# Attention with post-norm on eight cores: where the value products stand behind side work

**Profile.** The page is one execution under the profiler, slowest core; times in us unless marked ns, Lnnn a source line. Parts: engine busy times, 40 slices in busy tenths (PEclk is TensorE's granted clock), DMA queues, the critical chain, the costliest instruction groups (busy, mean ns, idle before and its releaser), DMA issues. The chain is left out here.

```text
span 2711.4 us, 46672 instructions; the slowest of 8 cores (2687.9 to 2711.4 us)
## 1 busy us (share of the span) xinstructions
PE 2378.8 (88%) x17032; PEld 1034.8 (38%) x17032; DVE 983.8 (36%) x2279; ACT 2265.1 (84%) x1964; POOL 405.7 (15%) x402
## 2 busy tenths in 40 slices
PE   5989999999999999999889989998999888745777
PEld 2333433343434433443334334433443334322333
DVE  3663343333433333433343324332433100016563
ACT  2439989999999998999899999999999999963444
POOL 1111111001110011111110111011101000015553
PEclk9999999999999999999999999999999999977899
DMA  7978278213332332133323333333332200021211
GB/s 198 254 212 196 52 161 220 82 67 114 110 93 84 110 109 59 71 101 103 106 100 116 113 71 112 110 115 63 113 113 77 36 5 5 5 101 62 94 63 62
DMA packets 78754, 273.63 MB, mean 101 GB/s; under 512 B 24516, under 2 KB 26820, under 8 KB 57670
## 3 DMA queue, kind: packets, MB, share of 16 engines
q1 hardware_dynamic: 48246, 223.26, 24.1%
q0 software_dynamic: 30288, 47.39, 9.6%
HBM read 250.50 MB, written 46.34 MB: 109 GB/s over the span
## 5 line engine op out<-in xcount | busy, mean ns | idle before, releaser
L1057 ACT ACTIVATE pt_sb<-ps_s,mhat_sb 128x1024 bf16<-128x1024 f32 (+1 forms) x1643 | 2055.3, 1332 | 137.4 <-PE ps_s L894 117.4
L909 PE MATMUL ps_x<-pt_sb,v_sb 64*65 64x512 bf16 x4096 | 1191.0, 381 | 12.8 <-DVE ctxT L1078 11.4
L909 PE MATMUL ps_y<-pt_sb,v_sb 64*65 64x512 bf16 x4096 | 1167.1, 381 | 5.9 <-DVE ctxT L1078 5.9
L894 PE MATMUL ps_s<-qd,kd 64*128 64x512 bf16 x4096 | 868.0, 378 | 153.8 <-ACT pt_sb L1057 151.3
L909 PEld LDWEIGHTS ps_y<-pt_sb,v_sb 64*65 64x65 bf16 x4096 | 404.1, 108 | 336.0 <-issue 154.3
L909 PEld LDWEIGHTS ps_x<-pt_sb,v_sb 64*65 64x65 bf16 x4096 | 414.5, 108 | 148.5 <-issue 66.0
L894 PEld LDWEIGHTS ps_s<-qd,kd 64*128 64x128 bf16 x4096 | 254.2, 95 | 500.6 <-issue 373.4
L853 POOL TENSOR_TENSOR ksq<-kpre 128x512 bf16<-128x512 bf16 x112 | 115.6, 1037 | 1251.1 <-PE ps_j L961 678.5
L1100 DVE TENSOR_SCALAR kpre<-ps_j,bk_sb 128x512 bf16<-128x512 f32 x112 | 84.0, 750 | 489.4 <-PE ps_j L934 489.4
L934 PE MATMUL ps_j<-xb,wk_sb 128*128 128x512 bf16 x896 | 233.9, 384 | 6.1 <-DMA wq_sb<-wq 5.0
L1076 DVE COPY ctxT<-ps_x 65x512 f32<-65x512 f32 x64 | 44.0, 687 | 375.9 <-PE ps_x L909 246.4
(11 more groups left out here) (146 smaller groups left out, 1551.5 us busy)
## 6 DMA issues: line engine op xcount, KB each, us to landing
xb<-xT_spill SPq DMA_DIRECT2D x96, 1024.0 KB, 5.2
xf<-x_t SPq DMA_DIRECT2D x32, 1024.0 KB, 11.7
cs_sb<-cs SPq DMA_DIRECT2D x128, 256.0 KB, 2.7
xT_spill<-xb SPq DMA_DIRECT2D x16, 1024.0 KB, 10.2
xb<-x_t POOLq DMA_DIRECT2D x13, 1024.0 KB, 12.8
v_sb<-v_spill SPq DMA_DIRECT2D x6, 2080.0 KB, 8.8
v_spill<-vsb POOLq DMA_DIRECT2D x16, 520.0 KB, 5.7
ctx_spill<-ctxn POOLq DMA_DIRECT2D x32, 256.0 KB, 2.8
```

The costliest lines, as they stand in the source:

```text
L894: return pe.matmul(ps_s[:, bank * 512:(bank + 1) * 512], kd[hp % 2][h][row:row + 64, (w // 2) * 128:(w // 2 + 1) * 128], qd[hp % 2][h][row ...
L909: r = pe.matmul((ps_x, ps_y)[half][0:65, :], v4[half * 64:half * 64 + 64, hp % 2, v_at(c), h * 65:h * 65 + 65], pt_sb[half * 64:half * 64 ...
L1057: act.activation(pt_sb[:, (u % 15) * 512:(u % 15 + k) * 512], ps_s[:, (u % 5) * 512:(u % 5 + k) * 512], AF.Exp, bias=mhat_sb[:, hp:hp + 1] ...
```

**Starting point.**

| what | value |
|---|---|
| time, median of 3 | 2715.23 us |
| the profiled execution's own time | 2713.03 us |
| span of its slowest core | 2711.4 us |
| PE (TensorE matmul) busy | 2378.8 us, 88% |
| ACT (ScalarE) busy | 2265.1 us, 84% |
| exponentials (L1057, ACT) | x1643, 2055.3 us busy, 137.4 us idle before, 117.4 of it for PE's scores (L894) |
| scores (L894, PE) | x4096, 153.8 us idle before, 151.3 of it for ACT's exponentials |
| values (L909, PE), ps_x and ps_y | x4096 each, 12.8 and 5.9 us idle before |

**Computes.**

```
x: [2, 8192, 1024], 16 heads of 64
q, k, v = x @ Wq + bq, x @ Wk + bk, x @ Wv + bv;  q, k = rope(q), rope(k)
ctx = softmax(q @ k.T / 8) @ v               # all 8192 keys, no mask
x = layernorm(x + ctx)
xr, xk = mix of x and the row before it (mu_r, mu_k)
out = layernorm(x + sigmoid(xr @ W_r.T) * (square(relu(xk @ W_k.T)) @ W_v.T))
```

**Modification.** A set MOVED is made of the two-bank groups that carry side work. Their values due are put ahead of those of the next group, so that in the program order the side work is followed by the scores of three banks and then by the values of five units. Groups that end a segment (64 units, one head and 512 queries), or follow two behind its end, keep their order. Where an odd number of half-height matmuls stands ahead of side work, one value half is still taken early. Nothing is computed in another way.

```diff
+    MOVED = set()
+    for g in range(len(GROUPS) - 1):
+        hp, t = slot_of(g) or (0, -1)
+        if t in PLAN[hp] and all(g not in (last_values(v // KC), last_values(v // KC - 1) + 2)
+                                 for v in VALUES[g]):
+            VALUES[g + 1] = VALUES[g] + VALUES[g + 1]
+            VALUES[g] = []
+            MOVED.add(g)
...
+            due = [[], []]
             halves = 0
...
-                last = (u + k - 1) % 2
-                due = [(v, half) for v in VALUES[g] for half in (1 - last, last)]
+                for half in range(2):
+                    due[half] += VALUES[g]
+
+                half = 1 - (u + k - 1) % 2
                 if slot_of(g) is not None and slot_of(g)[1] in PLAN[u // UPH]:
-                    if due and halves % 2 == 1:
-
-                        value_half(*due.pop(0))
+                    if halves % 2 == 1 and (due[half] or g in MOVED):
+
+                        if not due[half]:
+                            early = VALUES[g + 1].pop(0)
+                            due = [[early], [early]]
+                        value_half(due[half].pop(0), half)
...
-                for v, half in due:
-                    value_half(v, half)
-                    halves += 1
+                if not VALUES[g]:
+                    continue
+                while due[0] or due[1]:
+                    if due[half]:
+                        value_half(due[half].pop(0), half)
+                        halves += 1
+                    half = 1 - half
```

**Estimate beforehand.** ScalarE and TensorE were taken to limit the kernel in turns, TensorE when side work falls in. Late pairs 23 us plus early pairs 19 us make 42, less a few at segment ends: 39 us faster, 2676 us, range 2652 to 2708.

**After the run.** Change in run time: +0.7%.

The changed kernel takes 2732.99 us (median of 12) against 2715.62 us, a ratio of 1.007 with a 95% interval of 1.0047 to 1.0094.

A forecast was written before the change was run, and what follows sets the result against it.

The forecast's parts named there:

- Segment ends keep the old order and cost a few us of the gain: At segment ends, which keep the old order, a few us come off the 42 us, leaving 39 us.
- Moving the three-bank scores ahead of the values buys slack: At runs of side work, three-bank scores no longer wait 0.45 us for values; about 0.35 us more TensorE lag is absorbed.
- The size of that gain, 42 us: Over early and late pairs together, the slack was to save 42 us, before a few us lost at segment ends.
- The forecast slack of 0.35 us per run: Per run of side work: 0.45 us less a brief wait for the exponential that frees the banks, about 0.35 us.
- The late pairs: Late pairs, short side-work runs: about 10 of 13.3 us stall per 350 us goes, 23 us over some 820 us.
- The early pairs: Early pairs, bound by TensorE: 21 waits give back 0.3 us each, about 6 us per 350 us, 19 us in all.
- No matmul less and no change between kinds of matmuls saved: On TensorE, the change removes no matmul and saves no turnaround; five score units with side work need about 2.7 us.
- The rival: Ten value halves delay two-bank scores, moving the stall; with 0.05 us at some 590 side slots, 2745 us; no separate chance.

**Why the prediction was wrong.**

The prediction was 2676 us, 39 us faster; the change is 0.7% slower, some 17 us. It stayed within 2%, which the prediction held likeliest, but as a loss and by another mechanism: that was luck. The main cause of the loss is the first value half of a new segment, which the change puts ahead of the side work in the slot right behind the segment's end, 25 times in 63. There TensorE waits for VectorE to read `ps_x` and `ps_y` of the old segment into `ctxT` (1.1 to 1.9 us), with the side work and the next scores queued behind it. Its wait for `ctxT` grew from 17.3 to 55.8 us, and the exponentials lost 37.9 us at the segment edges (the six groups around a segment's end) while they gained 22.5 us inside the segments. With groups that have no values due kept out of the moved ones, and all else of the change left in, the kernel took 0.9924 of the time of the kernel before (0.9905 to 0.9944), 2690 to 2695 us. With those 25 early halves alone put into the kernel before, it took 1.0123 of it (1.0105 to 1.0141), 2748 to 2752 us.

Point by point:

- *Segment ends keep the old order and cost a few us of the gain.* This is the step that failed. The condition that leaves segment ends out looks at each value due in a group; the group behind an end has none, so the condition is true and the group is moved. The prediction read the condition as an intention, and not what it gives for an empty list; the line that takes a value early from the next group was not followed to that place. The term was set at 3 us of gain given up and measured 37.9 us of loss.
- *Moving the three-bank scores ahead of the values buys slack (a longer lag of TensorE before ScalarE runs dry), once per run of side work.* Right. The table gives the mean time from one two-bank exponential to the next (a period of five units), inside segments, worked out from the traces of all cores (us, number of periods in brackets). "First" and "second" count slots with half a projection that follow one another. The gain stands in the first one of each row of slots:

| period | before | changed |
|---|---|---|
| pairs 4 to 6, no side work (99) | 2.43 | 2.43 |
| pairs 4 to 6, first with half a projection (40) | 2.73 | 2.46 |
| pairs 4 to 6, second with half a projection (40) | 2.70 | 2.71 |
| pairs 0 to 3, first with half a projection (38) | 2.73 | 2.59 |
| pairs 0 to 3, later ones (191) | 2.71 | 2.70 |

- *The size of that gain, 42 us.* Too high by nearly half: 22.5 us were measured. The forecast slack of 0.35 us per run measured 0.27 us in the late pairs (40 first periods, 11 us) and 0.14 us in the early ones (38, 5 us); norms and small differences make up the rest. The late pairs (4 to 6) were forecast to gain 23 us and gained 14 inside the segments. The prediction let most of their stall go, 10 of 13.3 us per 350 us, but the second period of a run costs as much as before, and waits at segment edges stood in that sum too. The early pairs (0 to 3) were forecast to gain 19 us and gained 8. There TensorE was to win back 0.3 us at each of 21 waits for score banks, some 6 of 9.9 us from 700 to 1050 us; with the early halves taken out of the change it still waits 8.8 us:

```profile
PE ps_s L905 <- ACT pt_sb L1077: 8.8, 21, 0.9
```

- *No matmul less and no change between kinds of matmuls saved; TensorE needs about 2.7 us with side work.* Right: 2.70 to 2.71 us in later periods with either order. The Trainium skill's page "TensorEngine Tiling (Array Packing)", section Key Properties, says that a change of tiling mode drains TensorE. The trace is in line with it and shows a price at the borders of side work: pairs of scores or values of 64 rows start every 0.21 us, but a full projection starts 0.31 to 0.32 us behind the last scores in both kernels (737.37 to 737.69 us before, 697.80 to 698.12 us after), and the number of these borders did not change.
- *The rival: ten halves in a block delay the two-bank scores, and the kernel slows to 2745 us.* The direction was right by luck, and the mechanism was wrong. Inside segments, in periods with half a projection, the two-bank exponentials start 1.43 to 1.44 us behind their predecessor in both kernels. And 509 groups were still moved in the kernel that took 2690 to 2695 us.

**What to carry to other kernels.**

When work is moved ahead on an engine that takes it in program order, as TensorE does here, follow the first of it at every rare place (the end of a segment, an empty list) to the waits it brings along: 25 places with a wait of about 1.5 us outweighed a gain at nearly 80 runs of side work. An instruction that is taken early only to pair an odd half-height matmul saves some 0.1 us (an estimate: half of the 0.21 us from pair to pair) and must not be one that waits for another engine. Print which groups a condition catches, above all those with nothing in them.

**What the runs showed of the hardware.**

What a wait of 1.5 us on TensorE costs differs by whether the granted clock falls behind it. One wait of the changed kernel, and what follows (timeline of TensorE):

```profile
811.40 0.37 PE L919 MATMUL ps_y<-pt_sb,v_sb 64*65 64x512 bf16 x1 [1.49 <-DVE ctxT L1097]
811.70 0.46 PE L961 MATMUL ps_j<-ident_sb,ctxT 65*128 65x65 f32 x4
812.10 1.00 PE L904 MATMUL ps_s<-qd,kd 64*128 64x512 bf16 x3
812.48 0.63 PE L919 MATMUL ps_x<-pt_sb,v_sb 64*65 64x512 bf16 x1
812.90 0.63 PE L919 MATMUL ps_y<-pt_sb,v_sb 64*65 64x512 bf16 x1
...
813.32 0.63 PE L919 MATMUL ps_y<-pt_sb,v_sb 64*65 64x512 bf16 x1
...
817.03 0.38 PE L919 MATMUL ps_y<-pt_sb,v_sb 64*65 64x512 bf16 x1
817.24 0.38 PE L919 MATMUL ps_x<-pt_sb,v_sb 64*65 64x512 bf16 x1
```

and by windows (the granted clock is the figure ahead of the DMA share):

```profile
807.40:810.80 3.40, 2.51 (x17) 0.95 (x15) 1.67 (x3) 3.36 (x4) 1.04 (x1) 1.00 0.02 5
810.80:814.20 3.40, 2.80 (x17) 1.32 (x19) 2.95 (x9) 1.89 (x2) 0.07 (x1) 0.70 0.00 0
814.20:817.60 3.40, 3.24 (x21) 1.27 (x20) 1.15 (x3) 1.75 (x3) 0.74 (x1) 0.80 0.54 173
```

Behind the wait the value matmuls take 0.63 us and start every 0.42 us, against 0.38 and 0.21 us later: the lower of the clock's two levels, 1.2 GHz. The Trainium skill's page "TensorE: Matmul & The Clock Gate", section "Wait — 56ns, not 53.3ns?", gives 426.7 ns from start to start of 512-column matmuls at the lower level and 215.7 ns at the higher; the trace agrees. The wait of 1.48 us at 742 us was not followed by this; the granted clock stayed at 1.00 there:

```profile
740.00:744.00 4.00, 2.52 (x18) 0.85 (x16) 1.80 (x3) 1.92 (x2) 0.00 (x0) 1.00 0.15 61
744.00:748.00 4.00, 3.54 (x32) 1.76 (x30) 3.32 (x10) 3.97 (x4) 1.24 (x2) 1.00 0.00 0
```

The clock records of the traces part the two costs. Of the 25 edges with an early half in the changed kernel, 9 per core have a stretch at 1.2 GHz in them and last 2.4 us longer than before, and the other 16 last 0.9 us longer (means over all cores). So of the 36 us lost at these edges some 13 go with the lower clock. Between its first and its last exponential a core spent 20 us at 1.2 GHz in the kernel before, 58 us with the change, 20 us with the early halves taken out of it and 45 us with the early halves alone (medians over the cores). Why the clock fell behind some of these waits and not behind others is not shown.

Exponentials overlap. Most periods without side work take 2.42 us from start to start, though an exponential of two banks lasts 1.12 us and one of three banks 1.55 us on average, 2.67 us together.
